# A new order of units: where the next image's 1x1 convolution, the residual-weight unit and the taps stand

**Profiler page.** One profiled execution on the slowest core, in us unless ns is written; L12 is line 12 of the kernel. 1 busy time (PEld: TensorE's weight loads), 2 busy tenths in 40 slices (PEclk: granted clock), 3 DMA queues, 4 the chain that ended last, 5 costly groups with the idle time before them and its releaser, 6 DMA issues.

```text
span 3933.2 us, 53856 instructions
## 1 busy us (share of the span) xinstructions
PE 3573.3 (91%) x18816; PEld 2823.4 (72%) x18816; DVE 2757.5 (70%) x3609; ACT 1943.5 (49%) x2787; POOL 1.3 (0%) x8
## 2 busy tenths in 40 slices
PE   4489999898998989999899998989989898998979
PEld 3368587685967859677686876859678696776858
DVE  5668675786767669676786757867676696767833
ACT  4552735446264453735537364462644537355340
POOL 0000000000000000000000000000000000000000
PEclk8799999999999999999999999999999999999989
DMA  3245545455554555645455454555545556454545
GB/s 129 80 155 184 197 159 194 151 189 184 173 190 149 192 177 166 203 151 188 155 188 198 159 191 150 190 184 173 193 153 194 168 170 205 152 188 149 189 153 172
DMA packets 519950, 677.12 MB, mean 172 GB/s; under 512 B 27488, under 2 KB 420864, under 8 KB 519680
## 3 DMA queue, kind: packets, MB, share of 16 engines
q1 hardware_dynamic: 519680, 673.38, 51.9%
HBM read 404.84 MB, written 268.44 MB: 171 GB/s over the span
## 4 chain that ended last, share of the span: by engine, by line
PE 71%; DVE 10%; ACT 7%; issue 7%; DMA 3%; SPq 0%; ACTq 0%; DVEq 0%
PE pslot L488 52%; PE pslot L536 6%; PE pslot L656 6%; DVE xr L900 3%; PE psmall L641 3%; PE pgram L613 2%; DMA cols<-rows_to_columns 2%; PE pslot L600 2%; DVE Z L1012 2%; DVE fxl L887 1%; ACT padded L687 1%; DMA rows_to_columns<-staged 1%; DVE Z L1015 1%; ACT half_sq L822 1%; ACT staged L836 1%
## 5 line engine op out<-in xcount | busy, mean ns | idle before, releaser
L900 DVE SCALAR_TENSOR_TENSOR xr<-padded,dw_sb,xr 128x1024 f32<-128x1024 f32 x1024 | 1249.4, 1278 | 2.4
L848 ACT ACTIVATE fxh<-pslot,gate 128x512 fp32r<-128x512 f32 x256 | 161.6, 682 | 914.8 <-PE pslot L656 780.4
L488 PE MATMUL pslot<-eh,wah 128*128 128x256 f32 x2048 | 602.4, 294 | 0.0
L488 PE MATMUL pslot<-el,wah 128*128 128x256 f32 x2048 | 591.6, 289 | 0.0
L488 PE MATMUL pslot<-eh,wal 128*128 128x256 f32 x2048 | 590.1, 288 | 0.0
L1084 DVE SCALAR_TENSOR_TENSOR xs<-pslot,po_b,xs 128x512 f32<-128x512 f32 x512 | 360.9, 747 | 236.9 <-PE pslot L488 225.9
L887 DVE TENSOR_TENSOR fxl<-xs,fxh 128x1024 fp32r<-128x1024 f32 x256 | 306.4, 1221 | 274.6 <-ACT fxh L682 272.6
L488 PE MATMUL pslot<-fxh,wrh 128*128 128x512 f32 x1024 | 431.3, 421 | 67.1 <-DVE fxl L887 47.1
L488 PE MATMUL pslot<-fxh,pwh 128*128 128x512 f32 x1024 | 409.0, 399 | 2.9 <-DVE fxl L1065 2.8
L488 PEld LDWEIGHTS pslot<-el,wah 128*128 128x128 f32 x2048 | 402.8, 197 | 5.9
L488 PEld LDWEIGHTS pslot<-eh,wah 128*128 128x128 f32 x2048 | 402.2, 196 | 5.9
(11 more groups left out here) (116 smaller groups left out, 5264.7 us busy)
## 6 DMA issues: line engine op xcount, KB each, us to landing
xs<-in_x SPq DMA_DIRECT2D x128, 1024.0 KB, 5.5
xs<-in_x SPq DMA_DIRECT2D x512, 256.0 KB, 3.2
out_y<-xs SPq DMA_DIRECT2D x512, 256.0 KB, 2.3
rows_to_columns<-staged SPq DMA_DIRECT2D x128, 512.0 KB, 2.8
cols<-rows_to_columns SPq DMA_DIRECT2D x128, 512.0 KB, 4.5
columns_to_rows<-staged SPq DMA_DIRECT2D x128, 512.0 KB, 3.2
pix<-columns_to_rows SPq DMA_DIRECT2D x128, 512.0 KB, 4.6
staged<-in_reduce_wt SPq DMA_DIRECT2D x1, 512.0 KB, 3.2
```

The costliest lines, as they stand in the source:

```text
L488: mm = nc.tensor.matmul(dst, w[a], v[c], start=first and n == 0, stop=last and n == 2, skip_group_check=True)
L848: a = nc.scalar.activation(fxh[:, CT * (i % 2) + t, :], pslot[:, k, CH * t:CH * (t + 1)], ACT.Copy, scale=gate[:, t:t + 1])
L900: nc.vector.scalar_tensor_tensor(out=conv_out(t, j), in0=conv_view(t, j, tap), scalar=dw_sb[:, t, tap:tap + 1], in1=conv_out(t, j), op0=AL ...
```

**Starting point.**

| what | value |
| --- | --- |
| time of the profiled execution | 3934.95 us |
| its span | 3933.2 us |
| PE busy | 3573.3 us (91%) |
| DVE busy | 2757.5 us (70%) |
| ACT busy | 1943.5 us (49%) |
| share of the chain of waits that is PE / DVE / ACT / issue / DMA | 71% / 10% / 7% / 7% / 3% |
| mean granted clock | 0.956 |
| one depthwise tap (DVE, line 900) | 1278 ns, 1024 times |
| one half of the write-out of D4 on DVE (line 1065) | 744 ns, 256 times |
| one half of Z on DVE (line 1012) | 1221 ns, 128 times |
| square of D2 on ACT (line 822), in the stretch read | 1.02 us |

**Task.**

```python
xr = jnp.einsum('bchw,oc->bohw', x, reduce_w) + reduce_b[:, None, None]      # 1x1 convolution, 512 -> 256
xr = lax.conv_general_dilated(xr, dw_w, (1, 1), 'SAME', feature_group_count=MID, ...)   # 3x3, depthwise
xr = jax.nn.relu(batch_norm(xr + dw_b[:, None, None]))
fft_feat = jnp.fft.fft2(xr, norm='ortho')
qkv = fft_feat.reshape(Bsz, HEADS, MID // HEADS, HWn)
qn = qkv / jnp.maximum(jnp.sqrt(jnp.sum(jnp.abs(qkv) ** 2, axis=-1, keepdims=True)), NORM_EPS)
attn = jax.nn.softmax((jnp.einsum('bhcn,bhdn->bhcd', qn, qn) * temperature).real, axis=-1)
out = jnp.fft.ifft2(jnp.einsum('bhcd,bhdn->bhcn', attn, qkv.real), norm='ortho').real
g = sigmoid(relu(mean(xr) @ gate_w1.T + gate_b1) @ gate_w2.T + gate_b2)
fwm = jnp.fft.ifft2(fft_feat * jnp.fft.fft2(g[:, :, None, None] * xr)).real
y = jnp.einsum('bchw,oc->bohw', jnp.concatenate([out, fwm], axis=1), post_w) + post_b[:, None, None] + x
```

**Change tried.** The order of units, the places of the early taps, and the places where the next image's pixels are loaded.

```diff
--- before.py
+++ after.py
@@ -24,7 +24,7 @@
 CONV_ROWS = 16
 NCONV = S // CONV_ROWS
 CONV_OPS = len(TAPS) * 2
-CONV_EARLY = {("D2", 3): 3, ("D2", 4): 4, ("D2", 5): 4, ("D2", 6): 3, ("D2", 7): 2, ("A", 7): 4}
+CONV_EARLY = {("D2", 0): 2, ("D2", 1): 3, ("D2", 3): 3, ("D2", 4): 3, ("D2", 5): 3, ("D2", 6): 2, ("A", 7): 4}
 CONV_PER_POST = [4, 4] + [3] * 12 + [0, 0]
 PSLOTS = 3
 NST = 4
@@ -121,21 +121,24 @@
             order.append(("G", g - 3))
         if g >= 1:
             order.append(("D1", g - 1))
+        if g in (4, 6):
+            reduce_next(g // 2 - 2)
     order += [("G", 5), ("D1", 7), ("G", 6)]
-    reduce_next(0)
+    reduce_next(2)
     order += [("G", 7), ("CS", 0)]
-    for g in range(7):
+    for g in range(NG):
         order.append(("D2", g))
         if g == 0:
             order.append(("G2", 0))
         if g >= 1:
             order.append(("D3", g - 1))
-        if g < 5:
-            reduce_next(g + 1)
-    order += [("D2", 7)]
-    reduce_next(6)
-    order += [("D3", 6), ("D3", 7), ("W", 0), ("EDGE", 0), ("PE", 0), ("D4", 0)]
+        if g in (0, 1, 3, 5):
+            reduce_next({0: 3, 1: 4, 3: 5, 5: 6}[g])
+        if g == 6:
+            order.append(("W", 0))
+    order += [("D3", 7), ("EDGE", 0), ("PE", 0)]
     reduce_next(7)
+    order += [("D4", 0)]
     for i in range(NG):
         order.append(("P0", i))
         if i + 1 < NG:
@@ -414,20 +417,20 @@
                         residual(k)
                 for g in range(NG):
                     write_tiles(scr1, ("D1", g), b, last, g)
-                    if g == 3:
-                        next_x(2)
+                    if g in (3, 5):
+                        next_x({3: 2, 5: 3}[g])
                 wait_written(2, b)
                 read_tiles(cols, scr1, 0, cols_full)
                 read_tiles(cols, scr1, 1, cols_full)
-                next_x(3)
+                next_x(4)
                 for g in range(NG):
                     if g >= 1:
                         write_tiles(scr2, ("D3", g - 1), b, last, NG + g - 1)
                     if g + 2 < NG:
                         wait_filled(sp, ("D2", g), b, last)
                         read_tiles(cols, scr1, g + 2, cols_full)
-                    if 4 <= g + 4 < NCH:
-                        next_x(g + 4)
+                    if g in (1, 2, 4):
+                        next_x({1: 5, 2: 6, 4: 7}[g])
                     if g == 6 and not last:
                         residual(0)
                 if not last:
```

**Estimate beforehand.** PE was taken to bound the kernel, standing still some 17 us of about 241 us an image. 18 + 1 - 8 - 5, about 6 us an image, times 15 images: 85 us, giving 3850 us, between 3790 and 3905.

**Outcome.** Change in run time: +2.5%.

The changed kernel takes 4032.15 us, the median of four runs (4030.26 to 4033.3), against 3934.76 us for the kernel before beside it: a ratio of 1.0246, with a 95% interval of 1.0229 to 1.0264. It is slower by 97 us, or 6.5 us for each of the 15 images that have a next one. The forecast was 3850 us.

The account below looks back on a forecast made before the run.

Parts of the forecast that it names:

- the long wait for Z: Column phase: D3 waits 4.7 us for Z behind crowded DVE work; the change was to remove this wait.
- the spread taps: DVE's taps, sixteen crowded behind D2(3) to D2(7), are spread; part of what makes the 4.7, 3.5 and 1.6 us go.
- 3.5 us before D3(7): New wait after D2(7): square, two halves of Z, wal and two taps against 1.7 us of D3(6); about 3.5 us idle.
- The bare D4: A7 no longer stands between D4(0) and P0(0), so PE stands idle about 4.5 us there.
- W one D2 sooner: W evaluated one D2 before the end, so wal is ready when EDGE comes; EDGE's 3.5 us wait goes.
- The 1.6 us an image for the pixels' low part: Column phase: the wait for fxl, 1.6 us, goes with the change.
- The row phase: Two chunks move into it, where ACT gets air; about 1 us gained.
- the half clock: 1.2 GHz for 6 to 10 us after each long wait: 7 us an image lost before, some 5 after.
- 18 + 1 - 8 - 5: Per image: 18 us recoverable, 1 from ACT's air, less 3.5 and 4.5 us new waits, less 5 us half clock.
- the eight Z pairs: Column phase, DVE: eight Z pairs and sixteen taps crowd behind D2(3) to D2(7), so D3 waits 4.7 us.
- The strongest way to the other side: Both new waits longer, half clock over EDGE, first post unit and P0(0): 20 us an image against 18, 3960 us.
- the two spots that had been found: The new waits, before D3(7) (about 3.5 us) and between D4(0) and P0(0) (about 4.5 us).

Follow-up runs that it names:

- both edits: Changed kernel with chunks 5, 6 and 7 asked for beside D2(0), D2(1) and D2(2), and A7 put back behind D4(0): 3911.24 us, ratio 0.9929 to the kernel before.

**Why the prediction was wrong.**

**The main cause was not in the forecast at all.** The forecast counted PE, ACT and DVE work and never followed the diff's last part, the places of the loads; it put their cost at nothing without a reason. The next image's convolution chunk A4 had moved two column transforms up, but chunk 5's pixels were still asked for beside D2(1). ACT, which splits chunk 5 at the head of A4, stood 9.05 us for them in the image read. A4's slot then held up D2(3) by 5.15 us, and 69.4 us in the run. With that one load asked for one group earlier the kernel took 3954.5 us in place of 4032.2: 78 of the 97 us lost. This is the main cause of the slower time.

**The step that let the long wait for Z go failed.** The forecast had the 4.7 us wait disappear with the spread taps, and charged one new wait, 3.5 us before D3(7). In the image read there were five waits for Z, 8.6 us in all, with 1.13 us before D3(7) and 3.09 before D2(7), and in the run they rose from 93.7 to 150.8 us. The forecast had a chunk at "over 11 us of PE each"; the trace has it at 5.6 us, in the chain of waits of the changed kernel (start, us, what), where A0 stands in the row phase. This size did not enter the sum.

```profile
2125.59 5.59 PE pslot L491 x24
```

With two chunks fewer between the column transforms, whatever is late on ACT or DVE shows through; this is argued, as no run put the chunks back. And more than one thing is late. Moving eleven taps behind A7 left 114.5 us of these waits, and with the loads early and A7 put back as well 120.8 us, against 159.0 with the taps in place; so those taps explain under 40 us. Of the 120.8 us, 43 stand before D2(7), each 2.88 us long, where ACT writes out and centres A6 (1.25 + 2.19 us) before it squares D2(6), and DVE stands idle for the square. That ACT's order is the cause there is read from the trace and was not tried, and how the 150.8 us divide stays open.

**The bare D4 was right in mechanism and size, but not in what it was worth.** Forecast: about 4.5 us of idle before P0(0). Measured: 4.39 us, 68.7 us in the run. Yet putting A7 back behind D4(0) gained 28 us alone (4004.2 us), and 40 us with the loads early (3911.2 against 3950.9), because D4(0) then waits 34.5 to 39.9 us for its data from DRAM. The forecast took the data for ready. In the kernel before, 16.7 us lay between the end of D3(7) and D4(0), with W, the wait for `wal` and a slow EDGE in them; with both edits 9.8 us lay there, D4(0)'s own wait of 1.7 us included, as W had been moved away.

**W one D2 sooner did what was forecast.** EDGE no longer waits for `wal` (54.9 us before). The 1.6 us an image for the pixels' low part went as well: 47.1 us became 22.3, of which 18.6 is one wait at the start of the run.

**The row phase gave nothing.** About 1 us an image was forecast because ACT would get air. PE's waits there are the same: 17.8 us for `half_sq` before and after, and 21.4 against 21.7 us for `pix`.

**The clock was forecast to give back 2 us an image and gave none.** Seven were put down to the half clock before and five after; PE's busy time for the same instructions is within 3 us. EDGE and the output units got their full clock back in part (EDGE took 3.96 us, where it had taken 6.7 at 0.53), but other stretches lost it, above all behind the wait that the late load made: with that load asked for earlier PE busy fell by 19.6 us.

**The sum.** Forecast were 18 + 1 - 8 - 5 = +6 us an image, which over 15 images is 90 us and not the 85 that were written. The 3.5 us before D3(7) don't follow from their terms either. The square, 1.02, and Z, 2.44, less the 1.7 us of D3(6), make 1.8 us; with `wal` (1.2) and two taps (2.6) wholly in the way they make 5.6. And of the eight Z pairs that were said to crowd behind D2(3) to D2(7), five stand there. None of this decides the outcome. With the loads in time and A7 behind D4(0) the new order does gain (3911.2 us), but 24 us in the run. The strongest way to the other side had been put at 3960 us, from longer waits at the two spots that had been found. The loss came from a third.

**What to carry to other kernels.**

When units are moved, move what feeds them by the same distance, and check each engine's first wait inside the unit. Here ACT split the next chunk before it wrote out the present one, so a load late by one group held up a finished product and all that stood behind it. Before a filler is moved, read its length from the trace and ask what it covered where it stood: a chunk of 5.6 us between two transforms can hide 3.5 us of square and product, and nothing does once it is gone. Look also at what the filler puts ahead on the other engines: here its write-out and centring, 3.4 us, stood before the next square. And a wait that goes away is worth only the distance to the next one in line; here 68.7 us of wait for one thing stood before 34.5 us for another.

**What the runs showed of the hardware.**

TensorE's clock made one short wait cost more than its own length. Windows of the changed kernel: us, then busy time and instructions of PE, PEld, DVE, ACT and POOL, then granted clock, DMA share, GB/s.

```profile
2185.00:2190.00 5.00, 3.75 (x4) 1.17 (x4) 2.10 (x3) 4.92 (x6) 0.00 (x0) 0.50 0.00 0
...
2232.40:2236.40 4.00, 4.00 (x34) 4.00 (x33) 2.82 (x3) 1.02 (x1) 0.00 (x0) 0.86 0.96 267
...
2253.70:2260.00 6.30, 6.30 (x21) 5.14 (x22) 0.80 (x3) 3.83 (x10) 0.00 (x0) 0.57 0.00 0
```

Behind the 5.15 us in which PE stood for A4's slot the clock was granted at 0.50, the lower of its levels (1.2 GHz), and D2(3) took 3.75 us. Behind the 4.39 us before P0(0) it was 0.57 over 6.3 us. EDGE (second to last row) had 0.86 here, where it had 0.53 in the kernel before, and took 3.96 us where it had taken 6.7. Over the run, the load asked for earlier took 69.4 us of waiting away and 19.6 us of busy time with it, for the same 18816 matmuls. The Trainium skill, "Advanced Engine Details and Errata", section "Clock Domains", states that the array's clock is gated to 1.2 GHz when it is idle; the trace agrees, with 0.50 granted behind 5.15 us of idle time.
